# Key heads once for two query heads, and a channel rotation by four SBUF copies, in a small vision tower

## The edit

The weights of the second layer's queries and keys are reordered so that each of the 8 key heads is projected once (384 columns where there were 512) and meets both of its query heads; keys are masked once, in a tile of half the size. The two halves of a head lie in different blocks of 32 partitions. The rotation by the matrix goes: SyncE copies the four blocks of `qk_sb` crosswise into `qk_rot`, with the sign in the table of sines. The order on SyncE is the value copies of the first layer, those of the second, then the four.

```diff
-        kk = asb("kk", [128, KT, ROWS])
+        kk = asb("kk", [128, ROWS])
...
-        kx = [early(KT, 4, ROWS) for _ in range(2)]
+        kx = [early(KT, 4, ROWS), early(4, ROWS)]
...
                         spread_v(1)
+                        sp.wait_ge(qk_copied, s - 1)
+                        for q in range(4):
+                            sp.dma_start(qk_rot[32 * q:32 * q + 32], qk_sb[32 * (q ^ 1):32 * (q ^ 1) + 32]).then_inc(rotated, 16)
...
-                        P.tensor_tensor(qk_cos.rearrange("p (w j t) -> p w j t", w=2, j=2),
-                                        qk_sb.rearrange("p (w j t) -> p w j t", w=2, j=2),
-                                        bc(cosT, 2, [128, 2, 2, 128]), ALU.mult).then_inc(by_cos, 1)
+                        P.tensor_tensor(qk_cos, qk_sb, cosT, ALU.mult).then_inc(by_cos, 1)
...
-                        for t in range(KT):
-                            P.tensor_tensor(kx[1][:, t], bc(kk[:, t], 1, [128, 4, ROWS]), bc(hm4, 2, [128, 4, ROWS]),
-                                            ALU.mult).then_inc(AB[1]["kx"], 1)
+                        P.tensor_tensor(kx[1], bc(kk[:], 1, [128, 4, ROWS]), bc(hm4b, 2, [128, 4, ROWS]),
+                                        ALU.mult).then_inc(AB[1]["kx"], 2)
...
-                        A.activation(qk_sb, Lb[1][:], ACT.Copy).then_inc(qk_copied, 1)
+                        A.activation(qk_sb, Lb[1][:, 0:384], ACT.Copy).then_inc(qk_copied, 1)
...
-                        dve.wait_ge(rotated, s - 1)
-                        V.tensor_tensor(qk_sin.rearrange("p (w j t) -> p w j t", w=2, j=2),
-                                        Lb[3][:].rearrange("p (w j t) -> p w j t", w=2, j=2),
-                                        bc(sinT, 2, [128, 2, 2, 128]), ALU.mult).then_inc(by_sin, 1)
+                        dve.wait_ge(rotated, 64 * (s - 1))
+                        V.tensor_tensor(qk_sin, qk_rot, sinT, ALU.mult).then_inc(by_sin, 1)
...
-                        V.tensor_tensor(kk[:], c4[:, 2:4], s4[:, 2:4], ALU.add).then_inc(kk_ready, 1)
+                        V.tensor_tensor(kk[:], c4[:, 2], s4[:, 2], ALU.add).then_inc(kk_ready, 1)
...
-                    for j in range(4):
+                    for j in range(4 - l):
...
-                        T.matmul(Lb[3][:], rotm, qk_sb, start=True, stop=True).then_inc(rotated, 1)
```

More of the change, by code:

```diff
@@ L57, in program @@
 def program(nc, patches, tok_w, tok_b, pos, a_wqk, a_wv, a_wo, b_wqk, b_wv, b_wo, ln1, ln2, router,
-            expert_w, headmask4, headmask3, imagemask, window, causal, rope_cos, rope_sin, rotate,
+            expert_w, headmask4, headmask4b, headmask3, imagemask, window, causal, rope_cos, rope_sin,
             identity, lower, expert_iota, region_base, base_rows, thresholds, tile_ids, before, col_step,
@@ L228, in program @@
                    .rearrange("p (t d) -> p t d", d=DIM) for l in range(2)] for i in range(2))
-        wqk = [early(KT, 512) for _ in range(2)]
+        wqk = [early(KT, 512), early(KT, 384)]
         to_split = [(tokw, tokw_parts)] + [(w[l], p[l]) for l in range(2) for w, p in ((wv, wv_parts), (wo, wo_parts))]
@@ L237, in program @@
         posb, tokb, ln2w = early(DIM), early(DIM), early(DIM)
-        qk_sb, qk_cos, qk_sin = early(512), early(512), early(512)
-        hm4, hm3, imk, win, cau = early(4), early(CHUNKS * 3), early(IPG), early(7), early(SEQ)
-        cosT, sinT, rotm = early(2, 128), early(2, 128), early(128)
+        qk_sb, qk_cos, qk_sin = early(384), early(384), early(384)
+        qk_rot = early(384)
+        hm4, hm4b, hm3, imk, win, cau = early(4), early(4), early(CHUNKS * 3), early(IPG), early(7), early(SEQ)
+        cosT, sinT = early(384), early(384)
         routw = early(KT, EXPERTS)
@@ L252, in program @@
         late_consts = [(wo[0], a_wo), (win[0:ROWS], window), (wqk[1], b_wqk), (wv[1], b_wv), (ln1c[:], ln1),
-                       (cosT, rope_cos), (sinT, rope_sin), (rotm, rotate), (wo[1], b_wo), (cau[0:ROWS], causal),
+                       (cosT, rope_cos), (sinT, rope_sin), (hm4b, headmask4b), (wo[1], b_wo), (cau[0:ROWS], causal),
                        (ln2w[0:ROWS], ln2), (routw, router), (rb[:], region_base),
@@ L719, in body @@
                     if live(step, 2):
-                        dve.wait_ge(rotated, s - 1)
-                        V.tensor_tensor(qk_sin.rearrange("p (w j t) -> p w j t", w=2, j=2),
-                                        Lb[3][:].rearrange("p (w j t) -> p w j t", w=2, j=2),
-                                        bc(sinT, 2, [128, 2, 2, 128]), ALU.mult).then_inc(by_sin, 1)
+                        dve.wait_ge(rotated, 64 * (s - 1))
+                        V.tensor_tensor(qk_sin, qk_rot, sinT, ALU.mult).then_inc(by_sin, 1)
                         dve.wait_ge(by_sin, s - 1)
                         dve.wait_ge(by_cos, s - 1)
-                        c4, s4 = (x.rearrange("p (j t) -> p j t", j=4)[:, :, 0:ROWS] for x in (qk_cos, qk_sin))
+                        c4, s4 = (x.rearrange("p (j t) -> p j t", j=3)[:, :, 0:ROWS] for x in (qk_cos, qk_sin))
                         v = qm[1].rearrange("p t b r -> p t (b r)")
@@ L814, in scores @@
                     for t in range(KT):
+                        keys = kx[0][:, t] if l == 0 else kx[1]
                         for r in range(2):
@@ L817, in scores @@
                                 last = T.matmul(ps[0:ROWS, r, t * 144:(t + 1) * 144], qm[l][64 * r:64 * r + 64, t, b],
-                                                kx[l][64 * r:64 * r + 64, t, :, SEQ * b:SEQ * (b + 1)],
+                                                keys[64 * r:64 * r + 64, :, SEQ * b:SEQ * (b + 1)],
                                                 start=b == 0, stop=b == IPG - 1)
@@ L1379 @@
     by_slot = (slots[:, None] * HD + np.arange(HD)).reshape(-1)
-    bq, bk, bv = given["L0_ffn_wq"], rep(given["L0_ffn_wk"]), rep(given["L0_ffn_wv"])
+    heads1 = (2 * np.arange(8).reshape(2, 1, 4) + np.arange(2).reshape(1, 2, 1)).reshape(-1)
+    by_slot1 = (heads1[:, None] * HD + np.arange(HD)).reshape(-1)
+    group, half, head, dim = np.unravel_index(np.arange(128), (2, 2, 4, 8))
+    kv, part = 4 * group + head, 8 * half + dim
+    bq = np.concatenate([given["L0_ffn_wq"][:, (2 * kv + t) * HD + part] for t in range(2)], 1)
+    bk, bv = given["L0_ffn_wk"][:, kv * HD + part], rep(given["L0_ffn_wv"])
     gate, up, down = (given[f"L0_ffn_w_{n}"] for n in ("gate", "up", "down"))
@@ L1388 @@
     headmask4 = (ch[:, None] % 64 // HD == np.arange(4)).astype(f)
+    headmask4b = (kv[:, None] % 4 == np.arange(4)).astype(f)
     headmask3 = (row[:, None] // SEQ == np.arange(CHUNKS * 3) % 3).astype(f)
@@ L1395 @@
     ang = (np.arange(128) % SEQ).astype(f)[None] * inv[ch % 8][:, None]
-    rotate = np.zeros((128, 128), f)
-    for m in range(128):
-        rotate[m + 8 if m % HD < 8 else m - 8, m] = -1 if m % HD < 8 else 1
-    scaled = lambda t: np.stack([t * f(HD ** -0.5), t], 1)
+    scaled = lambda t: np.concatenate([t * f(HD ** -0.5), t * f(HD ** -0.5), t], 1)
     cols = [k % RING * EXPERT_COLS for k in range(EXPERTS)]
@@ L1408 @@
         a_wv=tiles(given["L0_attn_Wv"][:, by_slot]), a_wo=tiles(given["L0_attn_Wo"][by_slot]),
-        b_wqk=tiles(np.concatenate([bq, bk], 1)), b_wv=tiles(bv[:, by_slot]), b_wo=tiles(given["L0_ffn_wo"][by_slot]),
+        b_wqk=tiles(np.concatenate([bq, bk], 1)), b_wv=tiles(bv[:, by_slot1]), b_wo=tiles(given["L0_ffn_wo"][by_slot1]),
         ln1=np.ascontiguousarray(given["L0_ffn_ln1_w"].reshape(KT, 128).T), ln2=rows(given["L0_ffn_ln2_w"]), router=tiles(given["L0_ffn_router_w"]),
         expert_w=np.ascontiguousarray(np.concatenate([gu, dn], 2)),
-        headmask4=headmask4, headmask3=headmask3, imagemask=imagemask, window=window, causal=causal,
-        rope_cos=scaled(np.cos(ang).astype(f)), rope_sin=scaled(np.sin(ang).astype(f)), rotate=rotate,
+        headmask4=headmask4, headmask4b=headmask4b, headmask3=headmask3, imagemask=imagemask, window=window, causal=causal,
+        rope_cos=scaled(np.cos(ang).astype(f)), rope_sin=scaled(np.where(half[:, None] == 0, -1, 1) * np.sin(ang).astype(f)).astype(f),
         identity=np.eye(128, dtype=f), lower=(row[:, None] < row[None]).astype(f),
```

## The computation

```python
# first layer
h = _layernorm(h + attn(h, Wq, Wk, Wv, Wo))
# second layer: H = 16 query heads, KV = 8 key heads, HD = 16
def rot_half(t):
    t1, t2 = jnp.split(t, 2, axis=-1)
    return jnp.concatenate([-t2, t1], axis=-1)
h = _rmsnorm(x, ln1_w)
q = (h @ wq).reshape(B, S, H, HD)
k = (h @ wk).reshape(B, S, KV, HD)
v = (h @ wv).reshape(B, S, KV, HD)
q, k = (q * cos + rot_half(q) * sin, k * cos + rot_half(k) * sin)
k = jnp.repeat(k, H // KV, axis=2)
v = jnp.repeat(v, H // KV, axis=2)
scores = jnp.einsum('bqhd,bkhd->bhqk', q, k) / jnp.sqrt(jnp.float32(HD))
scores = jnp.where(causal[None, None], scores, jnp.finfo(scores.dtype).min)
attn = jax.nn.softmax(scores, axis=-1)
ao = jnp.einsum('bhqk,bkhd->bqhd', attn, v).reshape(B, S, H * HD)
x = x + ao @ wo
# router, top 2 of 8 experts of width 896, their weighted sum, layer norm
```

## The kernel as it stood

| | before |
|---|---|
| timed runs, median (lowest to highest) | 972.54 us (971.7 to 973.13) |
| profiled execution, its time | 968.88 us |
| profiled execution, its span | 967.2 us |
| TensorE busy | 824.7 us (85%) |
| VectorE busy | 578.6 us (60%) |
| ScalarE busy | 336.7 us (35%) |
| GpSimd busy | 522.5 us (54%) |
| mean granted TensorE clock | 0.93 of full speed |

### Profiler output for the unedited kernel

One profiled execution on the slowest core, in us unless ns is written; L12 is line 12 of the kernel. 1 busy time (PEld: TensorE's weight loads), 2 busy tenths in 40 slices (PEclk: granted clock), 3 DMA queues, 4 the chain that ended last, 5 costly groups with the idle time before them and its releaser, 6 DMA issues. The chain is left out here.

```text
span 967.2 us, 20289 instructions
## 1 busy us (share of the span) xinstructions
PE 824.7 (85%) x6165; PEld 756.3 (78%) x6166; DVE 578.6 (60%) x1511; ACT 336.7 (35%) x879; POOL 522.5 (54%) x431
## 2 busy tenths in 40 slices
PE   5789899999999999998861699999999999999300
PEld 4578798999989999898750599999999999999200
DVE  1555767777777776787644555555555555555376
ACT  1435365655656556555433011111111111111100
POOL 2555476677666777667654897381771800000374
PEclk9989899999999999999875799999999999999755
DMA  6114422222222222212112443313210131110143
GB/s 201 51 43 159 159 70 66 62 66 69 63 68 63 66 69 63 68 48 56 45 53 71 141 147 146 146 33 141 98 75 33 42 121 33 33 33 22 55 134 115
DMA packets 50854, 78.07 MB, mean 81 GB/s; under 512 B 11108, under 2 KB 42972, under 8 KB 49796
## 3 DMA queue, kind: packets, MB, share of 16 engines
q1 hardware_dynamic: 42148, 41.55, 14.5%
q0 software_dynamic: 6896, 35.39, 10.6%
q10 hardware_dynamic: 1776, 0.71, 0.3%
HBM read 45.84 MB, written 17.17 MB: 65 GB/s over the span
## 5 line engine op out<-in xcount | busy, mean ns | idle before, releaser
L1189 DVE CAST act_high<-L 128x512 fp32r<-128x512 f32 x86 | 53.7, 625 | 166.0 <-PE L L1317 166.0
L1071 POOL TENSOR_TENSOR w_high<-raw,nil 128x5376 fp32r<-128x5376 f32 x7 | 64.0, 9147 | 77.8 <-PE L L1295 77.7
L793 PE MATMUL L<-work 128*128 128x128 f32 x704 | 91.3, 284 | 4.2 <-ACT xt_high L460 3.3
L1293 PE MATMUL L<-w_high,act_high 128*128 x301 | 92.0, 306 | 0.0
L793 PEld LDWEIGHTS L<-work 128*128 128x128 f32 x704 | 85.0, 197 | 8.7 <-ACT xt_high L460 7.0
L358 POOL TENSOR_TENSOR ot_low<-work,ot_high 128x216 fp32r<-128x216 f32 x44 | 28.2, 641 | 115.9 <-ACT ot_high L490 115.9
L1295 PE MATMUL L<-w_high,act_low 128*128 x301 | 85.4, 284 | 0.0
L1294 PE MATMUL L<-w_low,act_high 128*128 x301 | 85.0, 283 | 0.0
L1073 POOL TENSOR_TENSOR w_low<-raw,w_high 128x5376 fp32r<-128x5376 f32 x7 | 82.6, 11795 | 0.5
L347 POOL TENSOR_TENSOR work<-work 108x768 f32<-108x768 f32 x44 | 69.3, 1574 | 21.9 <-DMA work<-work 21.9
L1102 POOL COPY cidx<-slot_all 128x4 uint32 (+1 forms) x9 | 1.9, 207 | 133.6 <-DMA expert_rows_out<-rr 133.5
(11 more groups left out here) (225 smaller groups left out, 2440.9 us busy)
## 6 DMA issues: line engine op xcount, KB each, us to landing
raw<-in_expert_w POOLq DMA_DIRECT2D x8, 2688.0 KB, 9.3
work<-work SPq DMA_DIRECT2D x396, 36.0 KB
work<-in_patches SPq DMA_DIRECT2D x22, 324.0 KB, 3.1
xa<-expert_rows_in SPq DMA_DIRECT2D x43, 128.0 KB, 2.0
expert_rows_out<-rr SPq DMA_DIRECT2D x22, 128.0 KB, 1.7
expert_rows_out<-hc SPq DMA_DIRECT2D x21, 128.0 KB, 1.7
residual<-res SPq DMA_DIRECT2D x22, 108.0 KB
raw<-residual POOLq DMA_DIRECT2D x1, 2304.0 KB, 11.1
```

The lines of the kernel that those rows point to most:

```text
L793: last = T.matmul(qk_bank[:, j * 128:(j + 1) * 128], wqk[l][:, t, j * 128:(j + 1) * 128], xt[l][:, t], start=t == 0, stop=t == KT - 1)
L1071: P.tensor_tensor(h, raw[e % RAW][:], nil[:].to_broadcast([128, EXPERT_COLS]), ALU.add).then_inc(high_part, 1)
L1189: V.tensor_copy(high, src).then_inc(high_done, 1)
L1293: T.matmul(ps, x[0], w_high, start=start, stop=False)
```

## Forecast, written ahead of the run

The prediction took a loop through SyncE's queue and VectorE's program order to bound the first half: 31.7 us a step, 11.5 us more, 230 us over 20 steps, plus some 10 us, giving 1212 us, range 1175 to 1265.

## On the chip

Change in run time: +24.6%.

The changed kernel takes 1212.62 us (median of 4 runs, 1212.16 to 1213.77) where the kernel before took 972.84 us beside it: a ratio of 1.2465, with a 95% interval of 1.2411 to 1.2519. The profiled execution has a span of 1211.2 us and a mean granted TensorE clock of 0.841, where it was 0.93.

A forecast was written before the change was run, and what follows sets the result against it.

The forecast's parts named there:

- The queue order: SyncE's queue: four rotation copies stand behind eighteen value copies holding it 714 ns each, so are issued until about 319.8 us.
- The path round the loop: VectorE's program order: first layer's maxima and next embedding add move behind the rotation's copies; the add feeds the next value copies.
- The return: From the product with the sines to the next start of value copies: estimated at 13 us, where it took 14.15.
- The sum of the loop: One step of the steady first half: 13.91 + 2.86 + 1.96 + 13 = 31.7 us, 11.5 us more than 20.24.
- Issuing and landing of the four copies: SyncE's rotation copies behind the value copies: 4 x 0.714 us to issue, then about 1.96 us to land.
- The clock: TensorE's clock may sag as it idles 10 us of every step; some 10 us together with two draining steps.
- The total: Whole kernel: 230 us over 20 steps plus some 10 us gives 1212 us; chance 0.97 of slower.
- The relief of TensorE: TensorE in the first half, with lighter VectorE and GpSimd work: could save 1.6 us a step, about 32 us.
- The shorter projection: Second layer's projection on TensorE: four of sixteen passes dropped, saving 4/16 of 1.97 us or 0.49 us a step.
- the dropped product: The rotation's product on TensorE: removing it saves 1.10 us a step.
- The side on which the time might have ended otherwise: SyncE's queue lets the rotation's copies through in time for 309.09 us: about 940 us; chance of faster 0.02.

## Afterwards

### Why the prediction was right, and which of its steps missed

**The main cause.** The change made the kernel 240 us slower, 972.8 to 1212.6 us, because VectorE waits, in program order, for four rotation copies that SyncE issues only behind the eighteen copies of about 0.77 us each that spread the values; the work that VectorE then does late is what the next eighteen value copies hang on. A step grew from 20.23 to 31.98 us. The numbers that show it: with the same copies issued but not waited for (and the rotation left out of the computation) the kernel took 957.6 us in one run; with the copies moved in front of nine of the eighteen it took 1066.2 us, 7.2 us a step less; with a product on TensorE in place of the copies and the keys shared it took 966.5 us.

**The queue order.** It was forecast that the copies would be issued only when the eighteen had been, and that this closes a loop. Right: the trace has them back to back, the eighteen from 340.41 us and the four from 354.44 us.

**The path round the loop.** It was forecast that the first layer's maxima and the embedding add for the next group move behind the wait in VectorE's order, and that the add leads to the next value copies. That is what the trace shows, with one link more: TensorE waits 10.30 us for the router's counts, which VectorE also makes late, makes the patch products of the embedding behind them, and the add waits 0.48 us for these. The return was put at 13 us partly because waits for TensorE would fall away; this one came up instead.

**The sum of the loop.** Forecast were 31.7 us a step; one step of the trace has 31.73 us and the mean of sixteen is 31.98 us. That it fits so closely is luck, as two terms missed and cancel. Issuing and landing of the four copies were put at 4.82 us and took 2.46 + 1.34 = 3.80 us: the four took 0.61 us each, not the 0.714 us of the value copies, and landed sooner. The return from the product with the sines to the next value copy was put at 13 us and took 13.90 us in that step, 14.70 and 13.45 us in the steps on either side of it. What exceeds 13 us is the clock: with TensorE kept at full clock the return was 12.62 us.

**The clock.** It was named as something that may sag, inside an allowance of some 10 us for the whole kernel. TensorE idles 10.3 us in each step, and for 4 us behind that its granted clock is 0.50, the level of 1.2 GHz, and its passes start 0.21 us apart and not 0.12. With TensorE kept busy through the wait by 36 products whose result nobody reads, the granted clock went from 0.83 to 1.00 and the kernel from 1212.6 to 1199.0 us: 13.6 us, nearly all of it made in eleven steps that were 1.2 us shorter each.

**The total.** 230 us were forecast for twenty steps and 10 us for the rest. On the two profiled executions, whose spans differ by 244.0 us, the twenty steps from the first eighteen value copies to the first draining step grew by 222.5 us (415.11 to 637.65), 11.1 us a step, since some of the first and the last of them grew by less. The step to the second draining step grew by 7.9 us, the stretch from there to the first zeroing of the experts' rows by 10.8 us, and 2.7 us lie elsewhere. So the steps were put too high and the rest too low; that the forecast of 1212 us lies within 1 us of 1212.6 us is luck.

**The relief of TensorE.** This step failed. The shorter projection and the dropped product were put at 1.6 us a step, 32 us in all, were the copies free. With the copies free the kernel gained 16.0 us, 0.74 us a step (20.23 to 19.49). The product's 1.10 us was read as its price. But the product stood partly in the shadow of a wait: before, the values' product began 2.04 us after the transposes before it, and with no rotation product between them 1.52 us after, and then it waited for ScalarE. The timelines of the kernel before, 307 to 310 us, and of the kernel that issues the copies and does not wait for them, 302 to 306 us:

```profile
307.16 0.72 PE L825 MATMUL X<-ident,work 108*108 108x108 f32 x6
...
309.20 1.01 PE L833 MATMUL X<-work 108*108 108x153 f32 x6
```

```profile
302.87 0.72 PE L828 MATMUL X<-ident,work 108*108 108x108 f32 x6
...
304.39 1.81 PE L836 MATMUL X<-work 108*108 108x153 f32 x12 [0.22 <-ACT work L477]
```

So the product was worth 0.52 us there, not 1.10. With the keys shared and the rotation kept as a product, one of 384 columns and 0.88 us, the same distance is 1.83 us (304.85 to 306.68 us) and the step 19.81 us: the shorter product was worth 0.31 us by the distance and 0.32 us by the step. The shorter projection saved what was forecast, 1.97 to 1.52 us. Together that is 0.97 us where the step gained 0.74; what took the rest was not found. The side on which the time might have ended otherwise, 940 us if the copies came in time, was therefore too low as well: the kernel that does not wait for them took 957.6 us.

**The other path for the copies.** Issued by ScalarE, right behind the copy that makes their source, they gave back 173.8 of the 239 us (1038.8 us against 1212.6, with 973.7 us before), not all. ScalarE was held for 2.54 us a step by issuing, and VectorE's normalisation was blocked for 3.7 us in eleven steps. No run takes the two apart. Two steps without the block took 22.1 and 22.2 us and eight with it 23.8 us, beside 20.23 us before, so an estimate from these steps is 2 us a step for the issuing and 1.6 us for the block; in the two steps without it the granted clock was 0.92, which is in their 2 us.

### What to carry to other kernels

Before a DMA is put in place of an operation on an engine, count what stands ahead of it in the issuing engine's program: here eighteen copies of 0.77 us ahead of four copies of 0.61 us made the reader wait 12 us a step. Then follow what its reader does next in program order, since everything behind a late instruction is late too, also on other engines, and if that feeds the same queue the delay is paid in every step, here 11.75 us. And an operation's busy time on a full engine is not its price where the next operation waits for another engine anyway: 1.10 us of product were worth 0.52 us.

### What the runs showed of the hardware

Issuing a DMA is not cheap beside the DMA. An SBUF-to-SBUF copy of 36 KB held SyncE's queue for 0.77 us, one of 48 KB 0.61 us, and a 108 KB store to HBM 0.37 us, while a rotation copy (48 KB) landed 1.9 us after its issue. The Trainium skill (page "DMA: Bandwidth & Descriptors", section "Issuing engines are not separate DMA queues") says that issuing from several engines saves only the sequencer's time to initiate a DMA, usually small relative to the DMA itself. Here it was not small: for one rotation copy it was 0.61 of 1.9 us, and issues in one queue add up, eighteen to 13.98 us. With the four copies moved to ScalarE, out of that queue, the kernel took 173.8 us less.

VectorE can be blocked for a whole run of GpSimd instructions. The normalisation, with both inputs in SBUF, took 0.43 us in most places. In the kernel whose ScalarE issues the copies it took 4.14 us where it began 0.04 us after the first of three GpSimd instructions that followed each other without a gap, and it ended 0.29 us after the last of them. The Trainium skill (page "SBUF — State Buffer", section "Who interferes with whom") says that a VectorE instruction with two SBUF inputs contends with a GpSimd instruction that reads SBUF, and its section "Summary: rules for kernel authors" says that the second one to issue fully blocks until the first finishes. The trace agrees on who is blocked, but not always on until when: in eleven steps the block lasted for all three GpSimd instructions, and in a twelfth (at 520.49 us) for the first alone, 1.74 us, though another followed without a gap. What decides between the two was not found. When GpSimd began 0.18 us after the normalisation, it took 0.51 us:

```profile
237.36 0.51 DVE L645 TENSOR_TENSOR work<-work,ri 108x256 f32<-108x256 f32 x1
...
237.54 1.69 POOL L348 TENSOR_TENSOR work<-work 108x768 f32<-108x768 f32 x1
```

The product with the sines shows the block of a single instruction. With the copies moved between the two sets of value copies it began 1.01 us after a GpSimd instruction (296.83 and 297.84 us), took 0.90 us where it takes 0.56 us alone, and ended 0.42 us after that one.
